# Layer gathers, the split of the messages on GpSimd, and a later spread in a graph network kernel

### Which function is being tuned?

```python
def _L0(node_features, edge_attr_8, edge_index):          # first pass
    row, col = edge_index[0], edge_index[1]               # 100000 edges, 3125 nodes, 16 features
    x_j = node_features[col]
    m = jnp.einsum('ei,ej,ijh->eh', x_j, edge_attr_8, W_msg_tp) * norm_msg_tp
    m = jax.nn.silu(m) @ W_msg_lin * norm_lin
    agg = jax.ops.segment_sum(m, row, num_segments=n_nodes)
    ...
def _nnconv(x, src, dst, edge_attr, Wn, bn, Wr, b, n):    # each of three layers
    w = jax.nn.relu(edge_attr @ Wn + bn).reshape(E, 16, 16)
    msg = jnp.einsum('ei,eio->eo', x[src], w)
    sums = jax.ops.segment_sum(msg, dst, num_segments=n)
    cnt = jax.ops.segment_sum(jnp.ones((E,)), dst, num_segments=n)
    return sums / jnp.maximum(cnt, 1.0)[:, None] + x @ Wr + b

x = layernorm(x + _L0(x, edge_attr_8, [src, dst]))
h = nnconv(nnconv(nnconv(x, ...), ...), ...)              # with edge_attr_16
out = layernorm(x + h)
```

### What does the change do?

In the layers, the second group of each pair (b = 1) has three tiles fetched by matmul instead of two, so GpSimd gathers five tiles for it; the first pass keeps six and two. The slots for these tiles go from four to five in both passes, so the columns that are made, stored and loaded for them grow from 4 to 5 tiles a pair of groups. The two subtractions that make the lower message parts move in the layers from VectorE to GpSimd, as `rest_and_low`, between the two halves of the gathers of the group two further on. On VectorE the spread of the group before moves from ahead of the products to behind them and behind the mask, and the copy of the mask ahead of the reduction.

```diff
--- before.py
+++ after.py
@@ -34,10 +34,13 @@
...
-FETCH_FROM = (6, 6)
+FIRST_FROM = 6
+FETCH_FROM = (6, 5)
 N_FETCH = tuple(G - t for t in FETCH_FROM)
...
 SLOTS = sum(N_FETCH)
+N_FIRST = G - FIRST_FROM
+FIRST_SLOT = tuple(SLOT[b] + N_FETCH[b] - N_FIRST for b in range(2))
@@ -46,11 +49,12 @@
...
-def gathers_done(u, b, h):
-
-
-    tiles = HALF if h == 0 else FETCH_FROM[b] - HALF
-    return u * (16 * tiles) + 16 * tiles
+def gathers_done(u, b, h, first=False):
+
+
+    tiles = HALF if h == 0 else (FIRST_FROM if first else FETCH_FROM[b]) - HALF
+    before = 0 if h == 0 or first else ROUNDS * 16 * (FIRST_FROM - FETCH_FROM[b])
+    return u * (16 * tiles) + (before + 16 * tiles)
@@ -303,11 +307,13 @@
...
         def _(pool):
-            def gather_group(rows, to, width, which, g, local):
+            def gather_group(rows, to, width, which, g, local, end, between=None):
                 b = local % 2
                 for h in range(2):
+                    if h == 1 and between:
+                        between()
                     pool.wait_ge(S["prod_done"], upto(g, 2, h + 1) - 4)
-                    for t in range(h * HALF, min((h + 1) * HALF, FETCH_FROM[b])):
+                    for t in range(h * HALF, min((h + 1) * HALF, end)):
                         pool.indirect_dma_start(
@@ -320,11 +326,27 @@
...
             for local in range(GROUPS):
-                gather_group(y_table, yg, ROW_Y, "dst", local, local)
+                gather_group(y_table, yg, ROW_Y, "dst", local, local, FIRST_FROM)
+
+            def rest_and_low(g, b):
+
+                pool.wait_ge(S["red_done"], upto(g, 1, 1))
+                pool.wait_ge(S["mid_part"], g + 1)
+                nc.gpsimd.tensor_tensor(rest[:, b, :], msg[:, b, :], top_half(msg[:, b, :]), ALU.subtract
+                                        ).then_inc(S["rest_done"], 1)
+                pool.wait_ge(S["rest_done"], g + 3)
+                pool.wait_ge(S["s_ready"], upto(g, 3, 0) - 3)
+                nc.gpsimd.tensor_tensor(parts[:, b, 2, :], rest[:, b, :], top_half(rest[:, b, :]), ALU.subtract
+                                        ).then_inc(S["low_done"], 1)
+
             for l in range(LAYERS):
...
                 for local in range(GROUPS):
-                    gather_group(table, xg, F, "src", l * GROUPS + (GROUPS + local), local)
+                    g = l * GROUPS + GROUPS + local
+                    gather_group(table, xg, F, "src", g, local, FETCH_FROM[local % 2],
+                                 (lambda: rest_and_low(g - 2, local % 2)) if local >= 2 else None)
+                for local in range(GROUPS - 2, GROUPS):
+                    rest_and_low(l * GROUPS + GROUPS + local, local % 2)
@@ -396,10 +418,10 @@
...
                 dve.wait_ge(S["y_row_mm"], upto(g, 1, 0) - 1)
-                s0, s1 = SLOT[b], SLOT[b] + N_FETCH[b]
+                s0, s1 = FIRST_SLOT[b], FIRST_SLOT[b] + N_FIRST
                 nc.vector.scalar_tensor_tensor(
                     out=x_masked[:, s0:s1, :], in0=lo_all[:, s0:s1, :], scalar=lane_of[:, 4:5],
-                    in1=w_ps[0][:, b * 512:b * 512 + N_FETCH[b] * P].rearrange("p (t e) -> p t e", e=P), op0=ALU.is_equal, op1=ALU.mult).then_inc(S["x_mask_done"], 1)
+                    in1=w_ps[0][:, b * 512:b * 512 + N_FIRST * P].rearrange("p (t e) -> p t e", e=P), op0=ALU.is_equal, op1=ALU.mult).then_inc(S["x_mask_done"], 1)
@@ -460,12 +482,12 @@
...
                 for h in range(2):
-                    dve.wait_ge(gathered[b][h], gathers_done(u, b, h))
-                    end = min((h + 1) * HALF, FETCH_FROM[b])
+                    dve.wait_ge(gathered[b][h], gathers_done(u, b, h, first=True))
+                    end = min((h + 1) * HALF, FIRST_FROM)
                     ins = multiply(yg[:, b, h * HALF * ROW_Y:end * ROW_Y], ea0_ps[b][:], h * HALF, end)
...
                         dve.wait_ge(S["y_row_mm"], upto(g, 1, 1))
-                        ins = multiply(w_ps[1][:, b * 512:b * 512 + N_FETCH[b] * ROW_Y], now, end, G)
+                        ins = multiply(w_ps[1][:, b * 512:b * 512 + N_FIRST * ROW_Y], now, end, G)
                     ins.then_inc(S["prod_done"], 1)
@@ -473,6 +495,7 @@
...
                 dve.wait_ge(free, g + 1)
+                dve.wait_ge(S["rest_done"], g + 1)
                 nc.vector.tensor_reduce(out=msg[:, b, :], in_=prod[:, b, 0:G * F * inner].rearrange("p (x i) -> p x i", i=inner),
@@ -560,16 +583,14 @@
...
-                if behind:
-                    low_part(g - 1, 1 - b)
-                    spread_group(g - 1, 1 - b)
                 products(g, u, b, 0)
...
                     mask_src(g + 1, u + b, 1 - b)
+                if behind:
+                    spread_group(g - 1, 1 - b)
+                place_mask(g, local, b, 1)
                 reduce_group(g, b, S["hi_part"], F)
-                place_mask(g, local, b, 1)
-                split_message(g, b, msg, S["red_done"], upto(g, 1, 1))
@@ -650,7 +671,6 @@
...
                 layer_group(end, (l + 2) * ROUNDS - 1, GROUPS - 1, 1, ahead=False)
-                low_part(end, 1)
                 spread_group(end, 1)
@@ -801,7 +821,7 @@
...
                 act.wait_ge(S["x_selected"], upto(g - GROUPS, 1, 1))
-                nc.scalar.activation(xg[:, b, FETCH_FROM[b] * F:G * F], cnt[:, 256 + b * 2 * F:256 + b * 2 * F + N_FETCH[b] * F],
+                nc.scalar.activation(xg[:, b, FETCH_FROM[b] * F:G * F], cnt[:, 384 + b * 3 * F:384 + b * 3 * F + N_FETCH[b] * F],
                                      ACT.Copy).then_inc(S["x_copied"], 1)
@@ -886,18 +906,18 @@
...
                 for t in range(N_FETCH[b]):
-                    at = 256 + b * 2 * F + t * F
+                    at = 384 + b * 3 * F + t * F
                     last = nc.tensor.matmul(cnt[:, at:at + F], x_masked[:, SLOT[b] + t, :], select[:], start=True, stop=True)
...
-                s0, s1 = SLOT[b], SLOT[b] + N_FETCH[b]
+                s0, s1 = FIRST_SLOT[b], FIRST_SLOT[b] + N_FIRST
                 pe.wait_ge(S["cols_made"], u + 1)
...
                     for part in range(3):
-                        last = nc.tensor.matmul(w_ps[0][:, b * 512:b * 512 + N_FETCH[b] * P],
+                        last = nc.tensor.matmul(w_ps[0][:, b * 512:b * 512 + N_FIRST * P],
                                                 tab_parts[:, part, c * P:(c + 1) * P], cols_new[:, 1, s0:s1, c, :], start=c + part == 0, stop=c + part == 5)
@@ -905,9 +925,9 @@
...
                 pe.wait_ge(S["prod_done"], upto(g, 2, 0) - 2)
-                for t in range(N_FETCH[b]):
+                for t in range(N_FIRST):
                     at = b * 512 + t * ROW_Y
-                    last = nc.tensor.matmul(w_ps[1][:, at:at + ROW_Y], x_masked[:, SLOT[b] + t, :], w_y[:], start=True,
+                    last = nc.tensor.matmul(w_ps[1][:, at:at + ROW_Y], x_masked[:, FIRST_SLOT[b] + t, :], w_y[:], start=True,
                                             stop=True)
```

### Where does the old version spend its time?

How to read it: one execution, slowest core, us unless ns; L and a number is a source line. 1 busy time by engine, 2 the same in 40 slices (tenths; PEclk the granted TensorE clock), 3 DMA queues, 4 the chain that set the end, 5 groups by cost and what they waited for, 6 DMA issues and landing times.

```text
span 3129.3 us, 71535 instructions
## 1 busy us (share of the span) xinstructions
PE 2756.2 (88%) x18947; PEld 2211.8 (71%) x18947; DVE 2939.9 (94%) x5278; ACT 2097.4 (67%) x4546; POOL 2247.0 (72%) x2359
## 2 busy tenths in 40 slices
PE   4888887778699999999989999999997999999998
PEld 3666666666477777777767777777776777777776
DVE  5899999999799999999979999999997999999998
ACT  4888888888366666666646666666665666666665
POOL 4777777777277777777747777777775777777774
PEclk7999999999889999999989999999998999999999
DMA  7554444444222232323223232222222322323221
GB/s 171 130 131 136 132 134 134 132 132 132 63 68 69 66 71 66 72 66 71 66 49 72 66 71 66 71 66 68 70 60 62 71 67 66 72 66 71 67 66 45
DMA packets 262920, 262.28 MB, mean 84 GB/s; under 512 B 60712, under 2 KB 185048, under 8 KB 262628
## 3 DMA queue, kind: packets, MB, share of 16 engines
q1 hardware_dynamic: 186836, 205.94, 21.8%
q0 software_dynamic: 75488, 54.16, 11.9%
q10 hardware_dynamic: 560, 1.81, 0.2%
HBM read 219.51 MB, written 42.15 MB: 84 GB/s over the span
## 4 chain that ended last, share of the span: by engine, by line
DVE 42%; issue 22%; DVEq 5%; PE 2%; ACT 2%; DMA 0%; POOL 0%; ACTq 0%
DVE prod L441 17%; DVE msg L476 11%; DVE spread L511 8%; DVE x_masked L530 1%; ACT parts L725 1%; DVE rest L482 1%; DVE q L501 1%; PE acc L929 1%; DVEq L438 1%; DVEq L435 1%; DVEq L501 1%; DVEq L509 1%; DVEq L648 0%; DVE parts L488 0%; DVEq L526 0%
## 5 line engine op out<-in xcount | busy, mean ns | idle before, releaser
L311 POOL DMA_INDIRECT xg<-node_table,idx_src x1764 | 1668.5, 946 | 636.8 <-issue 525.1
L929 PE MATMUL acc<-onehot,spread 128*128 128x392 bf16 x9408 | 1655.3, 333 | 77.4 <-DVE spread L511 76.5
L798 ACT ACTIVATE onehot<-iota,neg_hi 128x392 uint8<-128x392 f16 x2352 | 1239.6, 612 | 643.6 <-PE acc L929 643.6
L929 PEld LDWEIGHTS acc<-onehot,spread 128*128 128x128 bf16 x9408 | 1339.9, 146 | 330.9 <-DVE spread L511 89.7
L476 DVE TENSOR_REDUCE msg<-prod 128x128 f32<-128x2048 f32 (+1 forms) x392 | 788.6, 2012 | 0.1
L511 DVE TENSOR_TENSOR spread<-q,parts 128x1024 bf16<-128x1024 bf16 x1176 | 736.6, 681 | 0.2 <-ACT parts L720 0.2
L441 DVE SCALAR_TENSOR_TENSOR prod<-w_ps,xg 128x512 f32<-128x512 f32 x1176 | 727.6, 680 | 6.0 <-DMA xg<-node_table,idx_src 5.6
L311 POOL DMA_INDIRECT yg<-y_table,idx_dst x588 | 576.4, 980 | 217.0 <-issue 176.2
L868 PE MATMUL w_ps<-w_now,ea 112*128 112x256 bf16 x2352 | 364.0, 279 | 135.6 <-DVE prod L441 125.7
L881 PE MATMUL cnt<-cols_now,tab_parts 98*128 98x256 bf16 x3528 | 443.6, 276 | 2.3 <-ACT xg L804 2.3
L881 PEld LDWEIGHTS cnt<-cols_now,tab_parts 98*128 98x128 bf16 x3528 | 348.1, 99 | 67.8 <-issue 2.7
(11 more groups left out here) (125 smaller groups left out, 1165.7 us busy)
## 6 DMA issues: line engine op xcount, KB each, us to landing
cols_now<-one_hot_columns SPq DMA_DIRECT2D x294, 196.0 KB
ea<-edge_parts SPq DMA_DIRECT2D x294, 192.0 KB
xg<-node_table,idx_src POOLq DMA_INDIRECT x1764
lo_all<-lo_rows SPq DMA_DIRECT2D x394, 64.0 KB
one_hot_columns<-cols_new SPq DMA_DIRECT2D x50, 392.0 KB
hi_all<-hi_rows SPq DMA_DIRECT2D x50, 196.0 KB
yg<-y_table,idx_dst POOLq DMA_INDIRECT x588
edge_parts<-yh SPq DMA_DIRECT2D x147, 64.0 KB
```

The source lines that it names most:

```text
L311: pool.indirect_dma_start(out=to[:, b, t * width:(t + 1) * width], out_offset=None, in_=rows, in_offset=bass.IndirectOffsetOnAxis(ap=idx[w ...
L798: ins = nc.scalar.activation(high_byte[:, b, t], iota[:], ACT.Abs_reciprocal_sqrt, scale=STEP, bias=neg_hi[:, bass.ds(local * G + t, 1)])
L929: last = nc.tensor.matmul(acc[:, 0:HI], columns_of[:, :, t], onehot[:, b, t, :], start=False, stop=end and n == 2 and t == G - 1)
```

### How long did it take before?

| | before |
|---|---|
| time, median of 3 (us) | 3125.47 |
| the profiled execution: time, span (us) | 3131.39, 3129.3 |
| VectorE busy (DVE) | 2939.9 us, 94% |
| TensorE matmul busy (PE) | 2756.2 us, 88% |
| GpSimd busy (POOL) | 2247.0 us, 72% |
| ScalarE busy (ACT) | 2097.4 us, 67% |

### Faster or slower?

The edit cost 2.2% of the run time.

The changed kernel takes 3189.86 us (median of 4, 3186.86 to 3196.89) against 3124.44 us (median of 4): 1.0218 times the time before, 95% interval 1.0207 to 1.0230, or 65 us slower. The prediction had the direction, and 3190 lies in its range, but its 145 us of loss were more than twice the 65 measured.

The account below looks back on a forecast made before the run. The prediction took GpSimd's gathers and subtractions to bound the layers and its gathers to pace the first pass: 3125 + 141 (layers) + 5 (first pass), about 3270 us, range 3130 to 3380.

Parts of the forecast that it names:

- the first pass: Before the layers: columns widen by a quarter, 21 us over 49 pairs; GpSimd's gathers pace it too, so only 5 us added.
- GpSimd's list decides: In the layers: six gathers fill 7.50 us a group without waiting for other engines; no gain unless this work gets shorter.
- VectorE's saving of 0.61 us a group: In the layers: two subtractions leave VectorE, but the gain is off the path because it waits for GpSimd.
- The later spread on VectorE: In the layers: moving the spread later costs nothing at the rhythm of GpSimd's gathers and parts.
- the price of the two subtractions: On GpSimd in the layers: 1.10 us a group, making 7.97 us, 0.48 us more in 294 groups, 141 us.
- an upper bound: On GpSimd in the layers: with 0.30 us ahead of each subtraction, 1.21 us are added, making 8.08 us a group.
- The forecast's own bounds: On GpSimd in the layers: 7.48 us a group without pauses, 8.08 us with 0.30 us ahead of each subtraction.
- twice VectorE's time: Subtractions on GpSimd: the skill puts two-input elementwise work at about half VectorE's speed.
- an estimate of 1.22 us for the two: Both subtractions on GpSimd, priced at half VectorE's speed; this would make 8.09 us a group.
- one rhythm for all 294 groups: In all layers: GpSimd's work sets every group's pace, 7.97 us, 0.48 us more each, 141 us.

### Why the loss was forecast, and why it was half as large

**The main cause.** In layers 2 and 3 GpSimd, which already gathered without a break, was given more than was taken from it. The third tile that TensorE fetches in every second group takes half a gather a group off GpSimd, 0.62 us; the two subtractions that moved there from VectorE cost 0.75 to 0.78 us. The group went from 7.49 to 7.63 us, which makes 25.8 of the 57 us between the profiled spans, the largest single part. Two runs show it. With six gathers and the subtractions left on GpSimd the group took 8.27 us and the kernel 3350 us. With one of the two subtractions back on VectorE the kernel took 3140.63 us, 49 us less than the changed kernel, and layers 2 and 3 were 25.8 us shorter than before the change. The other 31 us go with the third tile: 17.4 ahead of the layers and 13.7 in layer 1. With both subtractions back on VectorE and the third tile kept, those two stages were 18.7 and 19.5 us longer than before.

**Right: GpSimd's list decides, in layers 2 and 3.** The forecast was that the kernel can't gain unless GpSimd's list gets shorter, and that VectorE's saving of 0.61 us a group would lie off the path. In layers 2 and 3 it did, and in the chain that ended last VectorE's share of the whole span fell from 42% to 2%, while GpSimd's, 0% before, rose to 43%. The later spread on VectorE, forecast to cost nothing, stayed in the run with one subtraction put back, whose layers 2 and 3 were shorter than before.

**Wrong: the price of the two subtractions.** The step that failed is the 1.10 us a group taken for them. It lay near an upper bound that puts the 0.30 us pause, which stands between two gathers, ahead of each subtraction too, and the reason given was the semaphore between the two. The trace of the changed kernel shows 0.03 us ahead of the first, 0.07 ahead of the second and 0.15 ahead of the gather that follows, and that gather's own 0.30 us is gone. So 0.03 + 0.41 + 0.07 + 0.40 + 0.15 = 1.06 us stand where 0.30 stood: 0.76 us. The forecast's own bounds, 0.61 us without any pause and 1.21 with one ahead of each, held it; the pick was 0.34 us too high, and 0.34 x 294 groups is 100 us. With 0.76 us in its place the sum is 6.87 + 0.76 = 7.63 us a group, the one measured in layers 2 and 3.

The misses partly cancelled, which is luck. With 0.76 us the forecast would have been 3125 + 41 + 5, about 3171 us, 19 below the measured 3190: the first pass was put 12 us too low, and 8 us are the difference between the medians (65 us) and the profiled spans (57). So 3270 is 80 us too high and not 100.

The Trainium skill ("Perfetto Trace Analysis", "GPSIMD Engine Instruction") says to time GpSimd's instructions by the spacing of their starts and not by their reported spans. The traces agree: the spans of the two subtractions add up to 0.81 us, while from the start of the first to the start of the next gather it is 1.03 us, and set against the gather's start without them the price is 0.75.

**Wrong: twice VectorE's time.** The subtraction of 128 elements a partition took 0.41 us on GpSimd and 0.30 on VectorE, 1.4 times; on GpSimd the starts of the two lie 0.48 us apart. The Trainium skill ("GPSIMD Engine Reference", section 3.1) has the ratio of 1.96 for 2048 elements, and about 2.6 cycles an element at 1.2 GHz for two inputs. By that 128 elements take 0.28 us, an estimate, and the other 0.13 us of the measured 0.41 would belong to the instruction, which no run separates. The price at this size goes by the measured 0.41; an estimate of 1.22 us for the two, which stood beside the forecast, did not enter its sum.

**Wrong: the first pass.** It was given 5 us, because GpSimd paced it and VectorE was seen to wait. It cost 17.4 us. The work was foreseen at 21 us: making the columns for five slots kept VectorE busy for 103.3 us in place of 85.4. What failed is the room. The wait ahead, counted as room, grew too: VectorE waited 28.1 us for the rows in place of 24.0, in 110 to 805 us. VectorE's 18.7 us of waiting for gathered rows are gone, and still, from 59 us to the first gather of the layers, its busy time grew by 20.4 us (717.5 to 737.9) and its idle time fell by only 3.0 (74.8 to 71.8): other waits took the place of that one. With four slots and everything else of the change in place, the first pass was not longer than before (848.8 us to the first gather of the layers against 851.4, one run), and with five it was 17 to 21 us longer in each of three kernels, so the fifth slot is shown as the cause. How much of it is the wider operation, how much the larger load, and how much TensorE's granted clock (a mean of 0.96 before, 0.93 in the changed kernel, 0.97 with four slots) wasn't tried.

**Missed: layer 1 has another limit.** The forecast used one rhythm for all 294 groups. In layer 1 TensorE also counts edges; it had 11 us of 560 idle before and none after. There the groups took 7.50 and 7.86 us in turn in all three kernels with the third tile, whether two, one or none of the subtractions stood on GpSimd. The layer lost 13.7 us, and with one subtraction taken off GpSimd again it stayed at 772 us against 771. So in that layer shortening GpSimd's list gives nothing back: the third tile filled TensorE. GpSimd's longer list, 0.14 us x 98 groups, would give the same 13.7 us, but by coincidence: the layer's rhythm was 7.68 us and not 7.63.

**Neither half pays alone, nor do both together.** Before, VectorE and GpSimd had lists of equal length. The third tile alone, with the subtractions on VectorE, took 3178 us; the subtractions alone on GpSimd, without the third tile, 3350; both together 3190. Together they freed VectorE of 0.61 us a group, but GpSimd's relief of 0.62 us did not pay for the 0.76 that it took over.

### What carries over to other kernels?

Where two engines run at the same rhythm, work moved from one to the other must be weighed against what leaves the receiver, and half a gather (0.62 us) had room for one subtraction (0.28 us), with which two layers were 25.8 us shorter than before, but not for two (0.76 us). Price an inserted instruction by what it does to the start of the one behind it: here the pause between two gathers was not paid by a subtraction that took its place. And look for the stages apart: the same change met GpSimd's limit in layers 2 and 3 and TensorE's in layer 1, and in the first pass it paid for wider columns.

### What did the runs show of the hardware that was not expected?

In these traces GpSimd's 0.30 us of "issue" stand between two gathers. A subtraction starts 0.03 us after a gather, and a gather 0.15 us after a subtraction, so two gathers with one subtraction between them start 1.53 us apart and without it 1.25. What the engine does in the pause, no run shows. A small subtraction on GpSimd came close to VectorE's time (0.41 against 0.30 us), with gathers ahead of it and behind it, and the gathers beside it kept their 0.94 to 0.96 us.
